# Values on chip, all experts' weights resident, and tiles of 128 rows in the mixture

**Profiler page.** How to read it: one execution, slowest core, us unless ns; L and a number is a source line. 1 busy time by engine, 2 the same in 40 slices (tenths; PEclk the granted TensorE clock), 3 DMA queues, 4 the chain that set the end, 5 groups by cost and what they waited for, 6 DMA issues and landing times. The chain is left out here.

```text
span 1706.0 us, 32559 instructions
## 1 busy us (share of the span) xinstructions
PE 1439.1 (84%) x12048; PEld 630.3 (37%) x12048; DVE 1305.2 (77%) x1950; ACT 1147.8 (67%) x1651; POOL 604.7 (35%) x913
## 2 busy tenths in 40 slices
PE   2579999999899947389999999457999999989994
PEld 1312222222768934112222223321222222276893
DVE  7499999997653237899999996749999999765323
ACT  5648988988343414368898987565888898834341
POOL 5533233332154544422333331253223323215453
PEclk9869999999699977779999999686999999969997
DMA  8622222221024731522222211062222221102475
GB/s 233 220 75 57 73 73 72 72 56 23 1 78 140 214 109 64 177 77 59 72 70 69 74 49 23 1 221 74 58 73 73 72 71 55 23 1 79 134 215 162
DMA packets 102456, 151.07 MB, mean 89 GB/s; under 512 B 23471, under 2 KB 71871, under 8 KB 101558
## 3 DMA queue, kind: packets, MB, share of 16 engines
q1 hardware_dynamic: 91178, 139.45, 26.6%
q0 software_dynamic: 11136, 9.72, 1.9%
HBM read 98.41 MB, written 51.26 MB: 88 GB/s over the span
## 5 line engine op out<-in xcount | busy, mean ns | idle before, releaser
L979 DVE TENSOR_REDUCE maxes<-f_att_ring 128x2 f32<-128x1024 f32 x512 | 605.8, 1220 | 32.2 <-PE f_att_ring L867 10.4
L1022 ACT ACTIVATE f_att_probs<-f_att_ring 128x1024 f32<-128x1024 f32 x512 | 518.4, 1025 | 59.7 <-PE f_att_ring L888 51.9
L908 PE MATMUL f_psl<-f_att_probs,v 128*9 128x256 f32 x4096 | 317.6, 383 | 3.4 <-DVE f_att_inverse L969 3.2
L979 DVE TENSOR_REDUCE maxes<-a_att_ring 128x2 f32<-128x1024 f32 x256 | 303.0, 1220 | 15.9 <-PE a_att_ring L867 4.9
L1022 ACT ACTIVATE a_att_probs<-a_att_ring 128x1024 f32<-128x1024 f32 x256 | 259.5, 1025 | 31.7 <-PE a_att_ring L888 27.8
L867 PE MATMUL f_att_ring<-k_stack,q_stack 48*128 48x512 bf16 x1024 | 206.2, 403 | 70.3 <-DMA k_stack<-k_dram 39.0
L888 PE MATMUL f_att_ring<-q_stack,k_stack 51*128 51x512 bf16 x1024 | 201.8, 391 | 1.9 <-DVE maxes L979 1.9
L908 PE MATMUL a_att_ps_o<-a_att_probs,v 128*9 128x256 f32 x2048 | 160.2, 386 | 1.7 <-DVE a_att_inverse L969 1.6
L1355 ACT ACTIVATE f_moe_hidden<-f_moe_psh,f_moe_weights 128x256 f32<-128x256 f32 x184 | 76.9, 471 | 111.5 <-PE f_moe_psh L1302 110.7
L867 PE MATMUL a_att_ring<-k_stack,q_stack 48*128 48x512 bf16 x512 | 103.3, 404 | 36.3 <-DMA k_stack<-k_dram 20.7
L1512 POOL DMA_INDIRECT done_dram<-f_moe_rows_out,f_moe_row_token x92 | 90.4, 983 | 104.6 <-DVE f_moe_rows_out L1474 90.6
(11 more groups left out here) (202 smaller groups left out, 1880.4 us busy)
## 6 DMA issues: line engine op xcount, KB each, us to landing
f_moe_weights<-in_mlp SPq DMA_DIRECT2D x46, 578.0 KB
q_stack<-q_dram SPq DMA_DIRECT2D x96, 96.0 KB
k_stack<-k_dram SPq DMA_DIRECT2D x96, 96.0 KB
v<-v_dram SPq DMA_DIRECT2D x24, 288.0 KB, 6.6
q_dram<-f_proj_part SPq DMA_DIRECT2D x16, 384.0 KB, 3.6
k_dram<-f_proj_part SPq DMA_DIRECT2D x16, 384.0 KB, 5.1
q_stack<-q_dram SPq DMA_DIRECT2D x96, 64.0 KB
k_stack<-k_dram SPq DMA_DIRECT2D x96, 64.0 KB
```

What stands on the lines that cost most here:

```text
L908: last = pe.matmul(ps_o[32 * g:32 * g + VW, j % 2, q], v_sb[b % 2][:, kt, 4 * j + g, :], probs[:, (8 * j + 2 * kt + g // 2) % PROBS, g % 2 ...
L979: dve.tensor_reduce(by_pair[:, quarter, :, c], ring_slot("queries", r * UNITS + w), AX.X, ALU.max).then_inc(q_maxed, 1)
L1022: act.activation(probs[:, v % PROBS], ring_slot("keys", b * UNITS + v), ACT.Exp, scale=SCALE).then_inc(exp_done, 1)
```

**Old kernel.**

| what | value |
|---|---|
| time, median of 3 runs | 1712.51 us (1710.81 to 1714.0) |
| the profiled execution's own time | 1707.79 us |
| its span in the trace | 1706.0 us |
| TensorE busy, share of the span | 84% |
| VectorE busy | 77% |
| ScalarE busy | 67% |
| GpSimd busy | 35% |
| expert slot loop of the last layer, from its first turned rows to the first row of `x_tok` | 1592.2 to 1691.9 us |
| loads of the experts' weights | 46 of 578.0 KB |
| stores of values, loads of values | 24 and 24, of 288.0 KB each |
| SyncE in the slot loop: end of a rows fetch to start of the weights fetch behind it, which reads the expert's number | 1605.26 to 1606.00 us |
| TensorE waiting for the first stacks in the first layer, longest | 17.4 us |

**Computes.**

```python
def _ffn(x):                                   # 16 heads of 8; 8 experts, hidden size 512
    q, k, v = split(_ln(x, ln1_g, ln1_b) @ Wqkv + bqkv)
    x = x + attention(q, k, v) @ Wo + bo
    xt = _ln(x, ln2_g, ln2_b)
    probs = softmax(xt @ gate_w)
    gate_val, expert_idx = max(probs), argmax(probs)      # one expert per token
    moe_out = (gelu(xt @ W1[expert_idx] + b1[expert_idx]) @ W2[expert_idx] + b2[expert_idx]) * gate_val
    rm = gelu(xt @ rW1 + rb1) @ rW2 + rb2
    coef = softmax(xt @ coef_w + coef_b)
    return x + moe_out * coef[:, 0:1] + rm * coef[:, 1:2]

x = x + 0.5 * _ffn(_layernorm(x))
x = x + _attn(_layernorm(x))
x = x + 0.5 * _ffn(_layernorm(x))
```

**Change tried.**

- The values stay in SBUF in one tensor for all batches, with the ones of the softmax's sums written once at the start; their stores and loads through DRAM are gone.
- The weights of all 8 experts are loaded at the start of the mixture and stay. The expert's number of a slot is read into a register by TensorE and by VectorE. VectorE copies the slot's first matrix into a ring of two (`w1_here`); the second matrix and its bias are read in place by the register.
- A tile has 128 rows, so there are 39 slots in place of 23, each with one indirect transfer back.
- The first biases of all slots are chosen ahead of the loop by six more VectorE operations and lie in `b1_here`.
- The hidden activations lie in the memory of `q_stack`. A rows fetch waits for `noted` in place of `out_moved`.

```diff
-ROWS = 256
+ROWS = 128
...
-        self.v_sb = [sb(f"v{i}", [P, TPB, HEADS, VW]) for i in range(2)]
+        self.v_sb = sb("v", [P, BATCH, TPB, HEADS, VW])
...
-        self.v_dram = dram("v_dram", [BATCH, P, TPB * HEADS * VW], F32)
...
+            dve.memset(k.v_sb[:, :, :, :, DH:].rearrange("p b t h w -> p (b t h) w"), 1.0).then_inc(zeroed, 1)
+            dve.wait_ge(zeroed, 3)
...
-                if s == 1:
-                    sp.wait_ge(v_moved, b + 1)
-                    sp.dma_start(k.v_dram[b], v_out[:, b % 2].rearrange("p t h w -> p (t h w)")
-                                 ).then_inc(v_stored[b % 2], 16)
...
-                        act.copy(v_out[:, b % 2, :, :, 0:DH], v_of(ps_v[:, b % 2])).then_inc(v_moved, 1)
+                        act.copy(k.v_sb[:, b, :, :, 0:DH], v_of(ps_v[:, b % 2])).then_inc(v_moved, 1)
...
             load_stack(sp, 0, 1)
-            load_v(k, sp, 0, 0, v_loaded)
             for r in range(BATCH + 1):
-                if 1 <= r < BATCH:
-                    sp.wait_ge(v_loaded, 16 * r)
-                    if r >= 2:
-                        sp.wait_ge(pv_done, BLOCKS // 2 * (r - 1))
-                    load_v(k, sp, r, r % 2, v_loaded)
...
-        weights = sb("weights", [P, W_RING, PACK])
+        weights = sb("weights", [P, E, PACK])
         rows_in = sb("rows_in", [P, W_RING, R, D + 1])
         row_token = sb("row_token", [P, W_RING, R], U32)
         feat = sb("feat", [P, 2, ROWS])
-        hidden = sb("hidden", [P, 2, FC, SEQ])
+        hidden = [q[:].rearrange("p a t -> p (a t)").bitcast(F32).rearrange("p (c t) -> p c t", c=FC)
+                  for q in k.q_stack]
...
-            def fetch_weights(n, s):
-                e = sp.value_load(tile_expert[0:1, bass.ds(n, 1)], min_val=0, max_val=E - 1)
-                sp.dma_start(weights[:, s, :], k.a["mlp"][bass.ds(e, 1)].rearrange("e p f -> (e p) f")
-                             ).then_inc(w_loaded[s], 16)
-
             def fetch_rows(n, s):
                 sp.dma_start(rows_in[:, s], sorted_dram[bass.ds(n * ROWS, ROWS), :].rearrange(
                     "(p r) d -> p r d", r=R)).then_inc(rows_loaded[s], 16)
 
-            sp.wait_ge(routed, 2)
-            for n in range(W_RING - 1):
-                fetch_weights(n, n)
+            sp.dma_start(b1_all[:], k.a["mlp"][0:E, :, B1_AT:B1_AT + FC].rearrange("e p c -> p e c")
+                         ).then_inc(b1_loaded, 16)
+            for e in range(E):
+                sp.dma_start(weights[:, e, :], k.a["mlp"][e]).then_inc(w_loaded, 16)
             sp.wait_ge(scattered, 16 * TILES)
             for n in range(W_RING - 1):
                 fetch_rows(n, n)
...
 
                 before = (s - 1) % W_RING
                 if not isinstance(n, int) or n >= 1:
-                    sp.wait_ge(out_moved, n)
+                    sp.wait_ge(noted, n)
                 if not isinstance(n, int) or n + W_RING - 1 < SLOTS:
                     fetch_rows(n + W_RING - 1, before)
-                    fetch_weights(n + W_RING - 1, before)
...
             def go_up(n, s):
-                pe.wait_ge(w_loaded[s], 16 * ((n - s) // STEP) + 16)
+                pe.wait_ge(w1_copied, n + 1)
                 pe.wait_ge(moved, n + 1)
                 for c in range(FC):
                     if isinstance(n, int) and n < 2:
...
                         pe.wait_ge(gelu, FC * n - 2 * FC + c + 2)
                     at = FC * (s % 2) + c
                     last = pe.matmul(ps_h[:, at // 2, at % 2 * ROWS:(at % 2 + 1) * ROWS],
-                                     w1_of(weights[:, s], c), feat[:, s % 2, :], start=True, stop=True)
+                                     w1_of(w1_here[:, s % 2], c), feat[:, s % 2, :], start=True, stop=True)
                     if c % 2 == 1:
                         last.then_inc(up, 1)
 
-            def go_down(n, s):
+            def go_down(n, s, e):
                 pe.wait_ge(gelu, FC * n + FC)
                 if isinstance(n, int) and n < 2:
                     pe.wait_ge(r_added, TPB * BATCH)
...
                 for r in range(R):
                     for c in range(FC):
                         last = pe.matmul(ps_y[:, s % 2, r * P:(r + 1) * P],
-                                         hidden[:, s % 2, c, r * P:(r + 1) * P],
-                                         w2_of(weights[:, s], c), start=(c == 0), stop=(c == FC - 1))
+                                         hidden[s % 2][:, c, r * P:(r + 1) * P],
+                                         w2_of(expert_pack(e), c), start=(c == 0), stop=(c == FC - 1))
                 last.then_inc(down, 1)
 
             def one(n, s):
                 if not isinstance(n, int) or n + 1 < SLOTS:
                     turn(n + 1, (s + 1) % STEP)
+                held[s] = expert_of(n)
                 go_up(n, s)
                 if not isinstance(n, int) or n >= 1:
-                    go_down(n - 1, (s - 1) % STEP)
-
+                    go_down(n - 1, (s - 1) % STEP, held[s - 1] if s else expert_of(n - 1))
+
+            held = {}
             pe.wait_ge(routed, 3)
             turn(0, 0)
+            pe.wait_ge(w_loaded, 16 * E)
             over_slots(pe, one, 0)
-            go_down(SLOTS - 1, (SLOTS - 1) % STEP)
+            go_down(SLOTS - 1, (SLOTS - 1) % STEP, held[(SLOTS - 1) % STEP])
 
         @block.scalar
         def _(act):
...
                     act.wait_ge(r_down, b - 1)
                 for c in range(FC):
                     act.wait_ge(r_up, FC * b + c + 1)
-                    act.activation(hidden[:, par, c, :], ps_h[:, c], ACT.Gelu,
+                    act.activation(hidden[par][:, c, :], ps_h[:, c], ACT.Gelu,
                                    bias=b1_of(res, c)).then_inc(r_gelu, 1)
 
             over_batches(act, res_one)
...
                     at = FC * (s % 2) + c
                     if c % 2 == 0:
                         act.wait_ge(up, FC // 2 * n + c // 2 + 1)
-                    act.activation(hidden[:, s % 2, c, 0:ROWS],
+                    act.activation(hidden[s % 2][:, c, 0:ROWS],
                                    ps_h[:, at // 2, at % 2 * ROWS:(at % 2 + 1) * ROWS], ACT.Gelu,
-                                   bias=b1_of(weights[:, s], c)).then_inc(gelu, 1)
-
+                                   bias=b1_here[:, bass.ds(n, 1), c]).then_inc(gelu, 1)
+
+            act.wait_ge(b1_ready, FC + 1)
             over_slots(act, one, 0)
 
         @block.vector
...
                                    ALU.mult))
             link(dve.tensor_reduce(ends[:], upto[:], AX.X, ALU.add))
 
-            link(dve.tensor_tensor(past[:], ends[0:1, :].unsqueeze(1).to_broadcast([1, SLOTS, E]),
+            link(dve.tensor_tensor(past[:], ends[:].unsqueeze(1).to_broadcast([P, SLOTS, E]),
                                    bcast_free(k.slot_marks[:], E), ALU.is_le))
             link(dve.tensor_reduce(n_past[:], past[:], AX.X, ALU.add))
-            dve.tensor_scalar(tile_expert[:], n_past[:], float(E - 1), None, ALU.min).then_inc(routed, 1)
+            dve.tensor_scalar(tile_expert[:], n_past[0:1, :], float(E - 1), None, ALU.min).then_inc(routed, 1)
 
             link(dve.tensor_tensor(ends[:], ends[:], n_tiles[:], ALU.subtract))
             link(dve.tensor_scalar(ends[:], ends[:], float(ROWS), None, ALU.mult))
...
             link(dve.tensor_reduce(best[:, 0], dst[:], AX.X, ALU.add))
             link(dve.tensor_copy(position[:], best[:, 0]))
             dve.sem_inc(routed, 2)
+
+            link(dve.tensor_scalar(expert[:], n_past[:], float(E - 1), None, ALU.min))
+            link(dve.tensor_tensor(chosen[:], bcast_free(expert[:], E),
+                                   k.slot_marks[:, 0:E].unsqueeze(1).to_broadcast([P, SLOTS, E]), ALU.is_equal))
+            dve.wait_ge(b1_loaded, 16)
+            for c in range(FC):
+                dve.tensor_tensor(b1_terms[:, :, c, :], chosen[:],
+                                  b1_all[:, :, c].unsqueeze(1).to_broadcast([P, SLOTS, E]),
+                                  ALU.mult).then_inc(b1_ready, 1)
+            dve.wait_ge(b1_ready, FC)
+            dve.tensor_reduce(b1_here[:], b1_terms[:], AX.X, ALU.add).then_inc(b1_ready, 1)
             dve.wait_ge(res_ready, 1)
 
             def add_res(b, par):
...
 
             over_batches(dve, add_res)
 
+            def expert_of(n):
+                return dve.value_load(tile_expert[0:1, bass.ds(n, 1)], min_val=0, max_val=E - 1)
+
             def move_feat(n, s):
 
-                dve.wait_ge(turned, n + 1)
+                held[s] = expert_of(n)
                 if not isinstance(n, int) or n >= 2:
                     dve.wait_ge(up, FC // 2 * (n - 1))
+                dve.tensor_copy(w1_here[:, s % 2], expert_pack(held[s])[:, 0:FFN]).then_inc(w1_copied, 1)
+                dve.wait_ge(turned, n + 1)
                 if not isinstance(n, int) or n >= W_RING:
                     dve.wait_ge(out_stored[s], 16 * R * ((n - s) // STEP))
```

(74 more changed lines are left out.)

**After the run.** Change in run time: +0.36%.

| kernel | time, median | runs | ratio to before, 95% interval |
|---|---|---|---|
| before | 1710.81 us (1707.18 to 1714.0) | 15 | |
| changed | 1717.62 us (1713.64 to 1721.45) | 15 | 1.0036 [1.0027, 1.0044] |

The change makes the kernel slower by 0.36%, about 6 us. The profiled execution of the changed kernel took 1715.97 us, with a span of 1714.2 us; that of before lay some 3 us under its median, so the two spans differ by 8.2 us.

A forecast was written before the change was run, and what follows sets the result against it. The prediction took a two-slot loop through the results' landing to bound the mixtures' slots; 1712.5 us plus 24 us for both mixtures minus 13.5 us for the projection gave 1723 us. It predicted 1722 us, between 1696 and 1748 us.

The forecast's parts named there:

- TensorE's work in a slot halves to 1.9 us: Mixture's slot loop: 128 rows halve TensorE's work, 73 us for 39 slots, a gain of 13 us if nothing else binds.
- a loop over two slots through the landing: Mixture's slot loop: add, landing and later features take 4.9 us per two slots; 39 slots take 96 us, 10 us more.
- The register reads add 2 us to each mixture: Mixture's slot loop: reading the expert's number lifts a slot to about 2.6 us if not hidden; 12 us put for each mixture.
- Both mixtures lose 24 us: Both mixtures together: 12 us more for each, from the two-slot loop and the register reads, 24 us in all.
- Keeping the values on chip gains 13.5 us: Projection: fewer stores on SyncE's queue gain about 6 us for each of two feed-forward layers, 1.5 us for the attention layer.
- The way to the other side: Mixtures: faster landing, slots of 1.9 to 2.1 us, each gaining 6 us or more; about 1687 us; chance of faster 0.29.
- The two mixture terms: Mixture's slot loop: the two-slot loop's 10 us more, and the register reads with which each mixture was put at 12 us.

**Why the prediction named the right outcome, and which of its terms were off.**

The prediction was 1722 us, slower; measured were 1717.6 us against 1710.8 us. **The main cause of the slower time is the tile of 128 rows: with 256 rows put back in the changed kernel it took 1703.9 us, beside 1713.4 us for the kernel before on the same chip, and by the ratios to the kernel before the small tiles cost about 15 us on top of that.** Each of 39 slots has 1.90 us of work for TensorE but lasts 2.44 us, since the landing of its results through a ring of four buffers and the reading of the expert's number into registers stand in its way. With rings of eight buffers and eight slots to a turn of the loop, the kernel that waits for the results of eight slots back took 1701.3 us, 12.7 us less than the same loop waiting four slots back. With rings of four and the register reads gone, with their arithmetic, it took 1700.0 us, some 18 us less than the changed kernel. With no reads and rings of eight it took 1679.0 us.

- **TensorE's work in a slot halves to 1.9 us, 73 us for 39 slots.** Right: without the two obstacles the slots ran back to back at 1.90 us and the loop took 76.0 us, from 88.6 us before.
- **Something else will bind: a loop over two slots through the landing, 2.45 us a slot.** The cause was rightly named, the landing through the ring of four, but its size and its path were not, so the slot's 2.44 us is partly luck. I took one transfer of 1.28 us off the 5.5 us between add and landing and kept the rest, 4.2 us. The landing got shorter as well: from the start of the last transfer 2.57 us in place of 3.38 us, 3.4 us from add to landing. The loop over two slots then needs only 4.2 us, 2.1 us a slot, and it seldom binds. In the changed kernel the chain of waits takes in the matmuls of two slots and closes over four slots in 9.78 us; without register reads it takes in those of one slot and closes over three in 6.58 us, 2.19 us a slot. I had left TensorE's own work out of the ring.
- **The register reads add 2 us to each mixture.** This step failed. I had a range of 2.45 to 2.6 us for the slot and held the reads for mostly hidden. Taking them out gave 18 us for two mixtures, 9 us each, or 0.23 us a slot. The read is 0.30 us on each engine's queue, and on VectorE the gap from the add to the next slot's copy is 0.64 us with it and none without. The rest of that gap is mostly arithmetic on registers, 0.19 us behind the read and 0.06 us at the copy.
- **Both mixtures lose 24 us.** By the two traces it was 12 us. The loop went from 88.6 to 95.6 us in the second mixture, 7 us and not 10: the last slots ran at 2.1 us and waited for no landing, likely since they hold no rows. Some 1.2 us were lost ahead of each loop, where the first two transfers of the sorted rows took 1.64 and 1.51 us beside the loading of the weights, in place of 1.11 and 1.01 us. (The choice of the first biases is seven operations on VectorE, not six; they stand behind the routing.) One transfer less at the end gave 1.6 us back (8.3 us in place of 9.9 us from the last add to the first row of the sum).
- **Keeping the values on chip gains 13.5 us.** The sign was right and the size off: the values alone gave some 8 us (ratio 0.9954), and some 4 us between executions with the same mean granted clock. In the first layer the keys' stores were issued within 24.3 us in place of 26.8 us, 2.5 us less where I had 3.4 us. SyncE then waited 10.0 us from the last store to the next load, 73.21 to 83.17, against 10.5 us before, so the landing hardly shortened; that the early loads of the stacks compete with the same stores is a likely reason and was not tried. TensorE's scores began 3.9 us earlier in the first layer, not 6 us; 1.3 us of that were there before the first store. The attention layer gained 0.5 us up to its first scores, not 1.5 us. In the first and in the last layer 1.4 and 1.5 us were lost again near the end of the attention, where TensorE's clock fell; the section on the hardware has it.
- **The way to the other side: slots of 1.9 to 2.1 us, 1687 us.** It did not happen, though the landing did become faster without the weights' traffic, which was its condition. With the landing out of the way by rings of eight the kernel took 1701.3 us, which is faster than before.

The two mixture terms erred in opposite directions, the landing too dear and the reads too cheap. The mixtures' loss and the values' gain were both forecast too large and stand with opposite signs, so that the sum came out only 4 us high is in part luck. Not settled is which engine's read costs more: they were only taken out together, and with the arithmetic on their numbers.

On the landing, the Trainium skill's page "DMA: Bandwidth & Descriptors", section "Anatomy of one DMA", has most of a small transfer's fixed time, about 2 us, in the confirmation that its last byte is in memory. The trace has a time of that size, 2.57 us from the start of a transfer of 64 KB to the go-ahead of VectorE; how much of it is the confirmation no trace here splits. The same page of the Trainium skill, section "Latency and other measured facts", says that a lighter load on memory makes that time smaller. The traces agree: it went from 3.38 to 2.57 us while the memory traffic in the loop fell from 200 to 48 GB/s. The number of transfers per slot changed too, but that is not needed for it: with 256 rows put back, two transfers a slot and 53 GB/s, results had landed within 2.27 us of the start of their second transfer, though one landing there took 3.74 us.

**What to carry to other kernels.**

Halving a tile halves an engine's work in a slot, but not the waits that come once a slot: the landing of a store and a register read. Before cutting tiles, follow the whole ring of work, from a result through its landing and the features and matmuls that wait for it to the next result that the chain reaches, and divide by the slots between the two. Here, without the register reads, that gave 2.19 us a slot (6.58 us over three) against 1.90 us of work. The landing alone would not have warned: 3.4 us over a ring of four are 0.85 us. Deepen the ring in the same change. A register read costs nothing where its engine waits for another one anyway: at 256 rows, with 3.73 us of TensorE's work in a slot, the reads cost nothing that the times resolve; at 128 rows they cost 9 us a mixture.

**What the hardware showed that was not expected.**

A read of one number from SBUF into a register took 0.30 us on TensorE's and on VectorE's queue. The Trainium skill's page "DMA: Bandwidth & Descriptors", section "Latency and other measured facts", gives about 600 ns as the least for a `tensor_load`, the name that the profile has for this read; here the median is half of that, and the measurement decides. What it cost VectorE between two operations was 0.64 us all the same, with the arithmetic on registers that the number needs.

Near the end of an attention, the same pause of TensorE was followed by a lower clock in one trace and by full speed in another. The stretches below answer to each other in the first layer, right behind a pause of 1.59 us that both traces have (the column PEclk is the share of full speed; 0.50 is 1.2 GHz, 1.00 is 2.4 GHz, and a figure between them means that the stretch had both). Before:

```profile
410.00:412.00 2.00, 1.85 (x24) 0.57 (x28) 1.08 (x2) 1.06 (x2) 0.00 (x0) 1.00 0.05 11
```

Changed:

```profile
407.00:409.00 2.00, 2.00 (x18) 0.28 (x19) 0.86 (x2) 0.86 (x1) 0.00 (x0) 0.60 0.10 24
409.00:413.00 4.00, 4.00 (x32) 0.95 (x32) 0.32 (x1) 2.21 (x3) 0.00 (x0) 0.77 0.22 66
```

The two reciprocals in that batch stand 9.37 us apart in place of 7.94 us, so it cost 1.4 us. The other six kernels with the values on chip have 9.36 to 9.42 us at this place, in each of the three layers. The kernel before has 7.94 us in its first and last layer, but 9.36 us in the attention layer between them, with a clock of 0.57 from 1044 to 1048 us behind the same pause. So the lower clock does not need the values on chip. As only one execution of each kernel was traced, and the 16 executions of the kernel before on one chip differ in their mean granted clock (0.910 to 0.914, with 1715 to 1708 us), how often it falls in which kernel is not shown, nor why.
